# Splitting the first attention's weight load, keys ahead of queries on TensorE, and expert loads released by the fourth masked head instead of the second

## The chip, the cores and the metric

The kernel runs on the 8 cores of one Trainium2 chip. All cores run the same program, each on 4 of the 32 batch elements, that is 512 of 4096 rows of 128 numbers. The cores do not talk to each other. The metric is device time in microseconds (us) of the slowest core; the profile shows one execution, core by core. Each core has five engines with queues of their own: TensorE (PE in the profile, its weight loads PEld), VectorE (DVE), ScalarE (ACT), GpSimd (POOL) and SyncE (SP), which here only issues loads and stores. They wait for each other by semaphores.

## The reference, cut to what matters

```python
# per batch element: x and ctx are (128 rows, 128 columns), float32
x = x + attn_top32(layernorm(x), ctx)       # one head; per row keep the 32 largest of 128 scores
x = x + ffn(layernorm(x))                   # 64 scalars, each through 16 hidden relus
x = x + attn_16heads(layernorm(x), ctx)     # 16 heads of 64, gated by tanh(gate)
x = x + moe(layernorm(x))                   # 8 experts, best 2 per row, gelu, hidden 512

def attn_top32(xn, ctx):
    q = xn @ Wq.T + bq;  k = ctx @ Wk.T + bk;  v = ctx @ Wv.T + bv
    s = q @ k.T / sqrt(128)
    s = keep the 32 largest of each row, others -inf
    return softmax(s) @ v @ Wo.T + bo
```

## The kernel before, in words

A core holds its four batch elements ("heads" j = 0 to 3 below) as four 128x128 blocks side by side in `x`, and works on them in two pairs p = 0, 1 (256 columns). The program is written by hand, one instruction list per engine; each engine goes through its list strictly in the order written, so the order of the lines is the order of the work. `then_inc` raises a semaphore when an instruction ends, `wait_ge` holds the engine until it has reached a value.

The loads are all issued by SP, in the order of its list (L237 to L259): first `x`, `wa` (six 128x128 blocks side by side: identity, Wq, Wk, Wv, Wo and the bias of v), `ctxT`, `cols` (column vectors), `rows` and `wk` (the keys' weights of the third layer, 512 KB). Then SP waits at L248 until two masked heads of the first attention exist (`a_p`), and issues the rest in one go: the weights of expert 0 (`w1raw`, `w2raw`, L245 and L246), `wv` (L250, the values' weights of the third layer, 512 KB), experts 1 and 2, `wq`, and so on.

The first attention (names with A) on each engine:

- DVE takes the statistics of x, normalises it (`apply`, L901), then chooses: `choose(p)` (L925 to L950) finds the 32 largest scores of every row of a pair in four rounds of maximum and replacement and at the end writes the masked heads (L949), each of which raises `a_p` by one. After `choose(0)` and `choose(1)` come `update_a(0)` and `update_a(1)` (L952 to L965), then `apply` for the next layer.
- PE, L358 to L431: turns the normalised blocks (`turn_x`, L336, by a product with the identity), multiplies by Wk (`keys_a`, L363), by Wq (`queries_a`, L367), forms scores (`scores_a`, L375), folds Wv, Wo and the bias into one matrix (L386, L387), turns the masked heads (`turn_pa`, L399) and applies them (`attend`, L407).
- Between these, PE does sixteen `fill(f)` (L338 to L355), work of the third layer that needs only `ctxT`: keys for f = 0 to 7 (needs `wk`), values for f = 8 to 15 (needs `wv`; the wait stands in `fill(8)`). ACT copies each result out (`copy_fill`, L692). The order on PE from the end of the first attention on:

```python
            turn_pa(1)
            fill(6)
            attend(1)
            for f in range(7, 10):
                fill(f)

            win = rows[:, R_WIN * P:R_WIN * P + M]
            turn_x(1, 0, bank(TURN[0]))
            fill(10)
            turn_x(1, 1, bank(TURN[1]))
```

- `turn_x(1, .)` is the start of the second layer, on which everything later depends. Its first products are at L429, its sixteen hidden relus are shared: ten go through ACT (L772) and PE with diagonal matrices `diag` (L436), six through DVE with a bias `biasB` (L984 to L998).
- POOL builds `diag` (L274) from the identity and `cols`, adds biases to x (L297), and splits each expert's weights into two 16-bit halves (`split_expert`, L279 to L291) as they land.
- ACT evaluates square roots, copies and exponentials in the order of its list (L698 to L787), and loads a function table for the exponential and back for the root (L681).

Of the kernel before, what the change touches and what calls it, by code (L numbers as in the profile page):

```python
# [21 lines left out]
ALU = mybir.AluOpType  # L22
# [4 lines left out]
P = 128  # L27
B = 32
J = B // CORES
# [4 lines left out]
JP = J // 2  # L34
# [44 lines left out]
def build(nc, t, out):  # L79
    with ExitStack() as ctx:  # L80
# [6 lines left out]
        def blk(a, j, n=1):  # L87
            return a[:, P * j:P * (j + n)]
# [13 lines left out]
        w1raw = sb("w1raw", [P, E, HID])  # L102
        w2raw = sb("w2raw", [P, E, HID])
        ident = blk(wa, A_ID)

        stats = sb("stats", [P, J, 6])
        mv = sb("mv", [P, J, 2])
# [73 lines left out]
        def bank(b):  # L181
            return ps[:, b, :]

        def pair(a, p):
# [11 lines left out]
        L1, L2, GT, LOGITS, TURN_D = (0, 1, 2, 3), (4, 5), 6, 7, (1, 7)  # L196


        ld_x, ld_ctx, ld_wa, ld_rows, ld_cols, ld_b2e, ld_wk, ld_wv, ld_wq, ld_wo = map(sem, (
            "ld_x", "ld_ctx", "ld_wa", "ld_rows", "ld_cols", "ld_b2e", "ld_wk", "ld_wv", "ld_wq", "ld_wo"))  # L200
        ld_e = [sem(f"ld_e{e}") for e in range(E)]
        stored = sem("stored")

# [5 lines left out]
            "a_setup", "a_wvo", "bias_a", "a_k", "a_kc", "a_q", "a_qc", "a_v", "a_vc", "a_s", "a_sc"))  # L209
        a_max, a_neg, a_exp, a_p, a_t, a_tc, a_o, x_a = map(sem, ("a_max", "a_neg", "a_exp", "a_p", "a_t", "a_tc", "a_o", "x_a"))  # L210

        b_c1, b_diag, b_s, b_r, b_mac, b_g, b_o, bias_b, x_b = map(sem, (
            "b_c1", "b_diag", "b_s", "b_r", "b_mac", "b_g", "b_o", "bias_b", "x_b"))

        f_mm, f_copy, q_mm, q_copy, q_copy0, q_mm1, q_copy1, tg_ok = map(sem, ("f_mm", "f_copy", "q_mm", "q_copy", "q_copy0", "q_mm1", "q_copy1", "tg_ok"))
        c_s, c_max, c_exp, c_rec, c_norm, c_t, c_tc, c_pv, c_o, c_out, bias_c, x_c = map(sem, (
# [18 lines left out]
        @block.sync  # L235
        def _(sp):
            sp.dma_start(x[:, :], t["x"]).then_inc(ld_x, 16)  # L237
            sp.dma_start(wa[:, :], t["wa"]).then_inc(ld_wa, 16)
            sp.dma_start(ctxT[:, :], t["ctxT"]).then_inc(ld_ctx, 16)
            sp.dma_start(cols[:, :], t["cols"]).then_inc(ld_cols, 16)  # L240
            sp.dma_start(rows[:, :], t["rows"]).then_inc(ld_rows, 16)
            sp.dma_start(wk[:, :], t["wk"]).then_inc(ld_wk, 16)

            def load_expert(e):
                sp.dma_start(w1raw[:, e, :], t["w1"][e]).then_inc(ld_e[e], 16)  # L245
                sp.dma_start(w2raw[:, e, :], t["w2"][e]).then_inc(ld_e[e], 16)  # L246

            sp.wait_ge(a_p, JP)  # L248
            load_expert(0)
            sp.dma_start(wv[:, :], t["wv"]).then_inc(ld_wv, 16)  # L250
            for e in range(1, 3):
                load_expert(e)
            sp.dma_start(wq[:, :], t["wq"]).then_inc(ld_wq, 16)
            for e in range(3, 6):
                load_expert(e)
            sp.dma_start(wo[:, :, :], t["wo"]).then_inc(ld_wo, 16)
            for e in range(6, E):
                load_expert(e)
            sp.dma_start(b2e[:, :], t["b2e"]).then_inc(ld_b2e, 16)  # L259
            for j in range(J):  # L260

                sp.wait_ge(d_comb, JP * (E * (j // JP) + E - 1) + j % JP + 1)
                sp.dma_start(out[:, P * j:P * (j + 1)], blk(acc, j)).then_inc(stored, 16)
            sp.wait_ge(stored, 16 * J)


        @block.gpsimd
        def _(pool):
            own = Own(pool, pool_own)
            pool.memset(eps[:, 0:1], LN_EPS)  # L270
            pool.memset(eps[:, 1:2], LN_EPS * LN_EPS).then_inc(eps_ok, 1)
            pool.wait_ge(ld_wa, 16)
            pool.wait_ge(ld_cols, 16)
            pool.tensor_tensor(diag[:, :, :], ident.unsqueeze(1).to_broadcast([P, PE_H, P]),  # L274
                               cols[:, C_W2:C_W2 + PE_H].unsqueeze(2).to_broadcast([P, PE_H, P]),
                               ALU.mult).then_inc(b_diag, 1)


            def split_expert(e):  # L279
                w1, w2 = w1raw[:, e, :], w2raw[:, e, :]  # L280
                pool.wait_ge(ld_e[e], 32)
                one = own.did(pool.tensor_scalar(w1, w1, float(W1SCALE), 0.0, ALU.mult, ALU.add))  # L282
                two = own.did(pool.tensor_scalar(w2, w2, float(W2SCALE), 0.0, ALU.mult, ALU.add))
                own.after(one)
                three = own.did(pool.tensor_scalar(w1hi[:, e, :], w1, 1.0, 0.0, ALU.mult, ALU.add))
                own.after(two)
                four = own.did(pool.tensor_scalar(w2hi[:, e, :], w2, 1.0, 0.0, ALU.mult, ALU.add))
                own.after(three)
                pool.tensor_tensor(w1lo[:, e, :], w1, w1hi[:, e, :], ALU.subtract)  # L289
                own.after(four)  # L290
                pool.tensor_tensor(w2lo[:, e, :], w2, w2hi[:, e, :], ALU.subtract).then_inc(e_split, 1)  # L291

            def add_bias(bias, normed, mark):

                pool.wait_ge(xn_ok, normed)
                xv = x[:, :].rearrange("p (j d) -> p j d", j=J)
                pool.tensor_tensor(xv, xv, bias.unsqueeze(1).to_broadcast([P, J, P]), ALU.add).then_inc(mark, 1)  # L297

            pool.wait_ge(ld_rows, 16)
            pool.wait_ge(a_wvo, 1)  # L300
            own.did(pool.tensor_tensor(boA[:, :], blk(wvo, 1), blk(rows, R_BO), ALU.add))
            own.after()
            add_bias(boA[:, :], J, bias_a)
            for e in range(E_A):
                split_expert(e)

            add_bias(blk(rows, R_BOUT), 2 * J, bias_b)
            for e in range(E_A, E_B):
                split_expert(e)
            pool.wait_ge(tg_ok, 1)  # L310
            own.did(pool.tensor_scalar(boC[:, :], blk(rows, R_BC), tgate[:, 0:1], 0.0, ALU.mult, ALU.add))

            pool.wait_ge(xn_ok, 3 * J)
            for e in range(E_B, E_C):
                split_expert(e)
            for u in range(2 * UNITS):
                if u == 4:
                    own.after()
                    add_bias(boC[:, :], 3 * J, bias_c)

                pool.wait_ge(c_rec, u + 1)
                pv = pr[:, u % 4, :].rearrange("p (a n) -> p a n", n=P)
                pool.tensor_tensor(pv, pv, prec[:, u % 4, :].unsqueeze(2).to_broadcast([P, 4, P]),  # L323
                                   ALU.mult).then_inc(c_norm, 1)
            for e in range(E_C, E):
                split_expert(e)
# [3 lines left out]
        def _(pe):  # L330
            def turn_x(n, p, b):

                for i in range(JP):
                    j = JP * p + i
                    pe.wait_ge(xn_ok, J * n + j + 1)
                    pe.transpose(blk(b, i), blk(xn, j), ident).then_inc(turned, 1)  # L336
# [19 lines left out]


            pe.wait_ge(ld_wa, 16)  # L358
            turn_x(0, 0, bank(TURN[0]))
            pe.wait_ge(ld_ctx, 16)  # L360

            def keys_a(p):
                pe.matmul(bank(KA[p])[:, 0:HALF], blk(wa, A_WK), pair(ctxT, p), start=True, stop=True).then_inc(a_k, 1)  # L363

            def queries_a(p):
                pe.wait_ge(xT_ok, p + 1)
                pe.matmul(bank(QA[p])[:, 0:HALF], blk(wa, A_WQ), pair(x32, p), start=True, stop=True).then_inc(a_q, 1)  # L367

            def scores_a(p):

                pe.wait_ge(a_kc, p + 1)
                pe.wait_ge(a_qc, p + 1)
                for i in range(JP):
                    j = JP * p + i
                    ins = pe.matmul(blk(bank(SA[p]), i), blk(qA, j), blk(kA, j), start=True, stop=True)  # L375
                ins.then_inc(a_s, 1)

            keys_a(0)
            turn_x(0, 1, bank(TURN[1]))
            queries_a(0)  # L380
            keys_a(1)
            scores_a(0)
            queries_a(1)
            fill(0)
            scores_a(1)
            pe.matmul(blk(bank(SETUP), 0), blk(wa, A_WV), blk(wa, A_WO), start=True, stop=True)  # L386
            pe.matmul(blk(bank(SETUP), 1), blk(wa, A_BV), blk(wa, A_WO), start=True, stop=True).then_inc(a_setup, 1)  # L387
            fill(1)
# [289 lines left out]
        def _(act):  # L678
# [15 lines left out]
            def copy_x(n, p):  # L694
                act.wait_ge(turned, J * n + JP * (p + 1))
                act.activation(pair(x32, p), bank(TURN[p])[:, 0:HALF], ACT.Copy).then_inc(xT_ok, 1)
# [15 lines left out]
            def copy_sa(p):  # L712
                act.wait_ge(a_s, p + 1)
                act.activation(pair(sA, p), bank(SA[p])[:, 0:HALF], ACT.Copy, scale=SCALE_A).then_inc(a_sc, 1)

            copy_x(0, 0)
            copy_ka(0)
            copy_x(0, 1)
            copy_qa(0)
            copy_ka(1)  # L720
            copy_sa(0)
            copy_qa(1)
            table(ACT.Exp)
            copy_sa(1)
            act.wait_ge(a_setup, 1)
# [145 lines left out]
        def _(dve):  # L871
# [46 lines left out]
            own.did(dve.scalar_tensor_tensor(wc1[:, :], c1[:, mine], 1.0, cols[:, C_W2 + PE_H:C_W2 + INNER], ALU.mult, ALU.mult,  # L918
                                             accum_out=sumwc[:, 0:1]))
            own.after()  # L920
            own.did(dve.tensor_tensor(biasB[:, 0:1], sumwc[:, 0:1], cols[:, C_B2:C_B2 + 1], ALU.add))


            def choose(p):
# [57 lines left out]
            def scale_h(k):  # L982
                h = PE_H + k
                scaled[k] = own.did(dve.tensor_scalar(hinge(k), bank(SB_DVE)[:, 0:HALF], cols[:, C_W1 + h:C_W1 + h + 1],  # L984
                                                      negc1[:, k:k + 1], ALU.mult, ALU.max))

            scale_h(0)
            for k in range(DVE_H):
                if k + 1 < DVE_H:
# [324 lines left out]
```

## Time and profile before

| | us |
|---|---|
| three runs | 142.4, 142.2, 141.87; median 142.2 |
| the profiled execution, its own time | 142.37 |
| span of its slowest core (core 3), first to last instruction | 140.5 |
| spans of its cores 0 to 7 | 140.4, 139.5, 139.6, 140.5, 140.0, 139.9, 138.7, 140.4 |

The own time of the profiled execution is 1.87 us longer than its slowest span; that part lies ahead of the first instruction and behind the last. In the profile an instruction group has a start (us from the span's start), a duration, the engine, the line, the operation, and in brackets how long its engine was idle before it and what ended that. The landing time of a load is from its issue until its semaphore is complete. The views below are of core 3, the slowest, and of core 0, which ends 0.1 us ahead of it; single rows of core 5.

### The profile page before, as it was taken

Reading aid. Unit: us, or ns where it says so; the run is one execution under the profiler, and the core shown is the slowest. Engines: PE = TensorE matmul, PEld = TensorE weight load, DVE = VectorE, ACT = ScalarE, POOL = GpSimd, SP = SyncE. Lnnn points to the kernel's source line nnn. Section 1 sums busy time; section 2 is a strip of 40 time slices with the busy share of each in tenths; the row PEclk is TensorE's granted clock in tenths of the full one; section 3 lists DMA queues with packets and bytes.
Section 4 is the critical chain, followed back from the end, with each engine's and each line's share of the span. In section 5 each row is a group of like instructions: output and inputs, shape, how many; then the busy total and the mean of one; then the engine's idle time right before and its main releaser. Section 6 shows DMA issues by size and latency. Waiting matters only on the chain.

```text
span 140.5 us, 3215 instructions; the slowest of 8 cores (138.7 to 140.5 us)
## 1 busy us (share of the span) xinstructions
PE 123.2 (88%) x1136; PEld 94.9 (68%) x1136; DVE 104.5 (74%) x308; ACT 102.2 (73%) x290; POOL 65.8 (47%) x76
## 2 busy tenths in 40 slices
PE   0199998879999999899997799988859999999993
PEld 0067544346446687698795588868756999989992
DVE  0775995769561798657769993999999986956683
ACT  4146997668387784789775778996736899997960
POOL 0060407799809377534442479999993000000000
PEclk9999999999999999999999999999986999999999
DMA  4950099999300000000000000000000000100001
GB/s 111 198 211 0 0 272 292 312 321 331 125 0 0 0 0 7 0 0 7 2 0 0 5 0 0 0 5 0 0 0 7 0 5 0 37 5 2 0 5 37
DMA packets 4208, 8.07 MB, mean 57 GB/s; under 512 B 600, under 2 KB 1120, under 8 KB 4192
## 3 DMA queue, kind: packets, MB, share of 16 engines
q1 hardware_dynamic: 4192, 7.86, 18.8%
q8 instruction: 9, 0.15, 0.4%
q14 instruction: 7, 0.06, 0.2%
HBM read 7.60 MB, written 0.26 MB: 56 GB/s over the span
## 4 chain that ended last, share of the span: by engine, by line
PE 53%; DVE 21%; ACT 12%; issue 6%; DMA 4%; POOL 1%; SPq 1%; DVEq 0%
ACT pr L800 5%; DMA ctxT_sb<-ctxT 4%; PE ps L584 4%; PE ps L355 4%; PE ps L585 4%; PE ps L586 4%; DVE kT L1170 4%; PE ps L436 3%; PE ps L540 3%; PE ps L494 3%; PE ps L542 3%; PE ps L541 3%; PE ps L535 3%; PE ps L473 3%; PE ps L505 3%
## 5 line engine op out<-in xcount | busy, mean ns | idle before, releaser
L800 ACT ACTIVATE pr<-ps,nmax 128x128 f32<-128x128 f32 x64 | 22.8, 379 | 9.5 <-DVE nmax L1027 9.5
L323 POOL TENSOR_TENSOR pr<-pr,prec 128x512 f32<-128x512 f32 x16 | 16.6, 1040 | 18.7 <-DVE prec L1035 18.7
L849 ACT ACTIVATE kT<-ps,cols_sb 128x256 f32<-128x256 f32 x44 | 17.6, 476 | 5.8 <-PE ps L542 5.5
L584 PE MATMUL ps<-w2hi,kT 128*128 128x128 f16 x88 | 15.5, 220 | 3.1 <-DVE vA L1186 2.1
L540 PE MATMUL ps<-xhi,w1hi 128*128 128x256 f16 x64 | 18.0, 282 | 0.0
L541 PE MATMUL ps<-xlo,w1hi 128*128 128x256 f16 x64 | 18.0, 282 | 0.0
L542 PE MATMUL ps<-xhi,w1lo 128*128 128x256 f16 x64 | 18.0, 282 | 0.0
L1170 DVE TENSOR_TENSOR kT<-kT 128x1024 f16<-128x1024 f32 x10 | 12.7, 1269 | 4.0 <-ACT kT L863 3.9
L586 PE MATMUL ps<-w2hi,kT 128*128 128x128 f16 x88 | 15.6, 221 | 0.0
L585 PE MATMUL ps<-w2lo,kT 128*128 128x128 f16 x88 | 15.5, 221 | 0.0
L800 ACT ACTIVATION_READ_ACCUMULATOR pr<-ps,nmax 128x1 f32 x64 | 14.0, 218 | 0.0
L1027 DVE TENSOR_REDUCE nmax<-ps 128x4 f32<-128x512 f32 x16 | 10.6, 681 | 3.7 <-PE ps L494 3.7
L505 PE MATMUL ps<-wa_sb,pr 128*128 128x128 f32 x64 | 10.3, 283 | 2.3 <-POOL pr L323 2.3
L863 ACT ACTIVATE kT<-kT 128x1024 f16<-128x1024 f32 x11 | 11.6, 1055 | 0.7
L584 PEld LDWEIGHTS ps<-w2hi,kT 128*128 128x128 f16 x88 | 8.7, 99 | 4.2 <-ACT vC L863 2.3
L1042 DVE COPY pts<-ps 128x512 f32<-128x512 f32 x16 | 10.9, 678 | 0.4 <-PE ps L505 0.3
L291 POOL TENSOR_TENSOR w2lo<-w2raw,w2hi 128x512 f16<-128x512 f32 x8 | 10.4, 1296 | 0.0
L289 POOL TENSOR_TENSOR w1lo<-w1raw,w1hi 128x512 f16<-128x512 f32 x8 | 10.2, 1276 | 0.0
L336 PE MATMUL ps<-wa_sb,xn 128*128 128x128 f32 x16 | 4.1, 326 | 7.0 <-DMA wa_sb<-wa 6.3
L505 PEld LDWEIGHTS ps<-wa_sb,pr 128*128 128x128 f32 x64 | 6.9, 140 | 4.7 <-POOL pr L323 3.8
L282 POOL TENSOR_SCALAR w1raw<-w1raw 128x512 f32<-128x512 f32 x8 | 6.0, 750 | 8.6 <-DMA w2raw<-w 4.8
L494 PE MATMUL ps<-kT,qT 64*128 64x128 f32 x128 | 9.3, 285 | 0.0
(145 smaller groups left out, 341.4 us busy)
## 6 DMA issues: line engine op xcount, KB each, us to landing
w1raw<-w SPq DMA_DIRECT2D x8, 256.0 KB, 7.5
w2raw<-w SPq DMA_DIRECT2D x8, 256.0 KB, 7.9
wk_sb<-wk SPq DMA_DIRECT2D x1, 512.0 KB, 7.4
wv_sb<-wv SPq DMA_DIRECT2D x1, 512.0 KB, 5.6
wq_sb<-wq SPq DMA_DIRECT2D x1, 512.0 KB, 6.8
wo_sb<-wo SPq DMA_DIRECT2D x1, 512.0 KB, 9.6
wa_sb<-wa SPq DMA_DIRECT2D x1, 384.0 KB, 5.1
rows_sb<-rows SPq DMA_DIRECT2D x1, 320.0 KB, 6.6
```

The lines of the kernel that those rows point to most:

```text
L323: pool.tensor_tensor(pv, pv, prec[:, u % 4, :].unsqueeze(2).to_broadcast([P, 4, P]), ALU.mult).then_inc(c_norm, 1)
L494: ins = pe.matmul(blk(bank(2 * (n % 2) + e), a), qT[r, 4 * g + a, P * j:P * (j + 1)], kT[r, 4 * g + a, P * j:P * (j + 1)], start=True, sto ...
L505: ins = pe.transpose(blk(bank(PT[u % 2]), a), blk(pr[:, u % 4, :], a), ident)
L540: pe.matmul(dst, wh, ah, start=True, stop=False)
L541: pe.matmul(dst, wh, al, start=False, stop=False)
L542: return pe.matmul(dst, wl, ah, start=False, stop=True)
L584: pe.matmul(result(s, i), hh, w2hi[:, e, w], start=(c == 0), stop=False)
L585: pe.matmul(result(s, i), hh, w2lo[:, e, w], start=False, stop=False)
L586: ins = pe.matmul(result(s, i), hl, w2hi[:, e, w], start=False, stop=(c == HC - 1))
L800: ins = act.activation(blk(pr[:, u % 4, :], a), blk(bank(u % 4), a), ACT.Exp, scale=-1.0, bias=nmax[:, u % 4, a:a + 1], accum_out=psums[:, ...
L849: act.activation(hid[s % 3][:, c, :], bank(L1[c])[:, 0:HALF], ACT.Gelu, scale=1.0 / W1SCALE, bias=cols[:, C_MB1 + k:C_MB1 + k + 1]).then_i ...
L1170: dve.tensor_tensor(hlo[s % 3], hid[s % 3], hhi[s % 3], ALU.subtract).then_inc(d_hlo, 1)
```

## The change

`wa` is loaded in two halves of three blocks: identity, Wq and Wk where the whole stood, and Wv, Wo and the bias (semaphore `ld_wa2`) behind `wk`, which now goes ahead of `rows`. PE waits for the first half and `ctxT` before anything, makes the keys of a pair ahead of turning that pair, and makes both pairs' queries ahead of both pairs' scores; ACT copies in the matching order. PE waits for the second half at L386. POOL's `diag` now also waits for DVE's `biasB`. And SP waits for four masked heads instead of two before it issues the expert loads, `wv` and all behind them.

```diff
+        WA_1 = A_WV * P
...
-            sp.dma_start(wa[:, :], t["wa"]).then_inc(ld_wa, 16)
+            sp.dma_start(wa[:, 0:WA_1], t["wa"][:, 0:WA_1]).then_inc(ld_wa, 16)
             sp.dma_start(ctxT[:, :], t["ctxT"]).then_inc(ld_ctx, 16)
             sp.dma_start(cols[:, :], t["cols"]).then_inc(ld_cols, 16)
+            sp.dma_start(wk[:, :], t["wk"]).then_inc(ld_wk, 16)
+            sp.dma_start(wa[:, WA_1:], t["wa"][:, WA_1:]).then_inc(ld_wa2, 16)
             sp.dma_start(rows[:, :], t["rows"]).then_inc(ld_rows, 16)
-            sp.dma_start(wk[:, :], t["wk"]).then_inc(ld_wk, 16)
...
-            sp.wait_ge(a_p, JP)
+            sp.wait_ge(a_p, J)
             load_expert(0)
             sp.dma_start(wv[:, :], t["wv"]).then_inc(ld_wv, 16)
...
             pool.wait_ge(ld_wa, 16)
             pool.wait_ge(ld_cols, 16)
+            pool.wait_ge(b_bias, 1)
             pool.tensor_tensor(diag[:, :, :], ident.unsqueeze(1).to_broadcast([P, PE_H, P]),
...
             pe.wait_ge(ld_wa, 16)
-            turn_x(0, 0, bank(TURN[0]))
             pe.wait_ge(ld_ctx, 16)
...
             keys_a(0)
+            turn_x(0, 0, bank(TURN[0]))
+            keys_a(1)
             turn_x(0, 1, bank(TURN[1]))
             queries_a(0)
-            keys_a(1)
+            queries_a(1)
             scores_a(0)
-            queries_a(1)
+            scores_a(1)
             fill(0)
-            scores_a(1)
+            pe.wait_ge(ld_wa2, 16)
             pe.matmul(blk(bank(SETUP), 0), blk(wa, A_WV), blk(wa, A_WO), start=True, stop=True)
...
+            copy_ka(0)
             copy_x(0, 0)
-            copy_ka(0)
+            copy_ka(1)
             copy_x(0, 1)
             copy_qa(0)
-            copy_ka(1)
+            copy_qa(1)
             copy_sa(0)
-            copy_qa(1)
             table(ACT.Exp)
             copy_sa(1)
...
-            own.did(dve.tensor_tensor(biasB[:, 0:1], sumwc[:, 0:1], cols[:, C_B2:C_B2 + 1], ALU.add))
+            dve.tensor_tensor(biasB[:, 0:1], sumwc[:, 0:1], cols[:, C_B2:C_B2 + 1], ALU.add).then_inc(b_bias, 1)
...
+            dve.wait_ge(b_bias, 1)
             scale_h(0)
```

## Rows read from the trace of the kernel before

**Rows 1.** The page's first line.
```profile
span 140.5 us, 3215 instructions; the slowest of 8 cores (138.7 to 140.5 us)
```

**Rows 2.** Spans by core (mean granted clock of TensorE behind).
```profile
core 0: 140.4 us, clock 1.000
```

**Rows 3.** Chain of waits, core 3, first attention: start us, us, what.
```profile
7.34 1.22 PE ps L363 x2
8.56 0.43 PE ps L336 x2
8.98 0.85 PE ps L367 x2
9.84 0.85 PE ps L363 x2
10.69 1.00 PE ps L375 x4
11.69 0.86 PE ps L367 x2
```

**Rows 4.** Core 0, DVE in order of time: start us, us, engine, line.
```profile
12.50 0.49 DVE L934 MAX8 top<-sA 128x8 f32<-128x128 f32 x2 [1.82 <-ACT sA L714]
...
16.78 0.08 DVE L949 DVE_READ_ACCUMULATOR maskedA<-work,ps 128x1 f32 x1
...
20.83 0.08 DVE L949 DVE_READ_ACCUMULATOR maskedA<-work,ps 128x1 f32 x1
```

**Rows 5.** Core 0, SP's queue in order of time.
```profile
16.89 0.33 SPq L245 DMA_DIRECT2D w1raw<-w  x1
17.74 0.43 SPq L250 DMA_DIRECT2D wv_sb<-wv  x1
```

**Rows 6.** Core 0, loads: size, us from issue to landing.
```profile
wv_sb<-wv SPq DMA_DIRECT2D x1, 512.0 KB, 6.9
```

**Rows 7.** Core 0, PE in order of time.
```profile
23.61 1.02 PE L352 MATMUL ps<-ctxT_sb,wk_sb 128*128 128x512 f32 x2
24.69 1.98 PE L355 MATMUL ps<-wv_sb,ctxT_sb 128*128 128x512 f32 x4
26.51 0.38 PE L336 MATMUL ps<-wa_sb,xn 128*128 128x128 f32 x2
```

**Rows 8.** Core 5, PE in order of time.
```profile
24.17 1.98 PE L355 MATMUL ps<-wv_sb,ctxT_sb 128*128 128x512 f32 x4 [0.41 <-DMA wv_sb<-wv]
```

**Rows 9.** Core 3 by stretches: engines' busy us, PEclk, DMA share, GB/s.
```profile
4.00:6.00 2.00, 0.00 (x0) 0.00 (x0) 1.75 (x11) 0.60 (x2) 0.00 (x0) 1.00 0.88 149
...
7.00:8.00 1.00, 0.68 (x3) 0.58 (x3) 0.27 (x2) 0.25 (x1) 0.13 (x1) 1.00 1.03 349
...
10.00:12.00 2.00, 2.00 (x8) 1.44 (x7) 0.45 (x4) 1.10 (x3) 0.19 (x1) 1.00 0.00 0
```

**Rows 10.** Core 3, PE in the last stage, in order of time.
```profile
103.49 0.22 PE L584 MATMUL ps<-w2hi,kT 128*128 128x128 f16 x1 [2.06 <-DVE vA L1186]
...
105.05 0.42 PE L540 MATMUL ps<-xhi,w1hi 128*128 128x256 f16 x1
```

**Rows 11.** Core 3 by stretches, the same stage.
```profile
104.00:105.00 1.00, 1.00 (x18) 1.00 (x16) 1.00 (x2) 0.00 (x0) 1.00 (x2) 0.78 0.00 0
...
107.00:108.00 1.00, 0.82 (x4) 0.28 (x2) 1.00 (x5) 0.67 (x3) 0.00 (x0) 0.51 0.00 0
```

**Rows 12.** Core 0, PE, the same stage.
```profile
103.33 0.22 PE L584 MATMUL ps<-w2hi,kT 128*128 128x128 f16 x1 [2.07 <-DVE vA L1186]
...
104.67 0.27 PE L540 MATMUL ps<-xhi,w1hi 128*128 128x256 f16 x1
```

**Rows 13.** Core 3, POOL in order of time: its first large instruction.
```profile
7.87 2.32 POOL L274 TENSOR_TENSOR diag<-wa_sb,cols_sb 128x1280 f32<-128x1280 f32 x1 [7.00 <-DMA cols_sb<-cols]
```

**Rows 14.** Core 3, the eight loads of w1raw.
```profile
DMA to landing us min/median/max: 3.3/7.5/10.4
```

**Rows 15.** Core 3, DVE in order of time: the second pair's update.
```profile
23.54 0.61 DVE L961 SCALAR_TENSOR_TENSOR x_res<-ps,rA,x_res 128x128 f32<-128x128 f32 x2 [1.41 <-issue]
```

More of the change, by code:

```diff
@@ L196, in build @@
         L1, L2, GT, LOGITS, TURN_D = (0, 1, 2, 3), (4, 5), 6, 7, (1, 7)
-        ld_x, ld_ctx, ld_wa, ld_rows, ld_cols, ld_b2e, ld_wk, ld_wv, ld_wq, ld_wo = map(sem, (
-            "ld_x", "ld_ctx", "ld_wa", "ld_rows", "ld_cols", "ld_b2e", "ld_wk", "ld_wv", "ld_wq", "ld_wo"))
+        ld_x, ld_ctx, ld_wa, ld_wa2, ld_rows, ld_cols, ld_b2e, ld_wk, ld_wv, ld_wq, ld_wo = map(sem, (
+            "ld_x", "ld_ctx", "ld_wa", "ld_wa2", "ld_rows", "ld_cols", "ld_b2e", "ld_wk", "ld_wv", "ld_wq", "ld_wo"))
         ld_e = [sem(f"ld_e{e}") for e in range(E)]
@@ L210, in build @@
         a_max, a_neg, a_exp, a_p, a_t, a_tc, a_o, x_a = map(sem, ("a_max", "a_neg", "a_exp", "a_p", "a_t", "a_tc", "a_o", "x_a"))
-        b_c1, b_diag, b_s, b_r, b_mac, b_g, b_o, bias_b, x_b = map(sem, (
-            "b_c1", "b_diag", "b_s", "b_r", "b_mac", "b_g", "b_o", "bias_b", "x_b"))
+        b_c1, b_bias, b_diag, b_s, b_r, b_mac, b_g, b_o, bias_b, x_b = map(sem, (
+            "b_c1", "b_bias", "b_diag", "b_s", "b_r", "b_mac", "b_g", "b_o", "bias_b", "x_b"))
         f_mm, f_copy, q_mm, q_copy, q_copy0, q_mm1, q_copy1, tg_ok = map(sem, ("f_mm", "f_copy", "q_mm", "q_copy", "q_copy0", "q_mm1", "q_copy1", "tg_ok"))
```

## The prediction, made before the changed kernel ran

> **What bounds the kernel now.** I read the page first, then the spans by core, the chain of waits, and then the first 30 us engine by engine in order of time, because all parts of the change lie there. The slowest core's span is 140.5 us [rows 1], core 0's is 140.4 [rows 2]; the execution's own time is 142.37 us, so 1.87 us lie around the span, and the median of the runs, 142.2, is 0.17 us below this execution. Everything behind the first attention hangs on x, and x passes from layer to layer on a single path, so a delay at the start of the second layer is kept to the end.
>
> The first attention has a front and a tail. In the front PE is the path: keys, turning, queries, keys, scores follow each other without a hole from 7.34 us to 11.69 [rows 3], behind the landing of `ctxT`. When the first pair's scores are copied, DVE starts choosing, at 12.50 on core 0, has two masked heads at 16.86 and all four at 20.91 [rows 4]: 8.41 us, without a hole.
>
> The tail has a second string, which the reader should follow through three views. SP wakes at the second masked head and issues expert 0 at 16.89 and `wv` at 17.74 [rows 5], 0.85 us later. `wv` lands 6.9 us after its issue [rows 6], at 24.64. PE's `fill(7)` starts at 23.61 and `fill(8)`, the first that needs `wv`, at 24.69 [rows 7]: 0.05 us behind the landing. So the load is not early at all; on core 5 the row says it outright, PE stood 0.41 us for `wv` [rows 8]. And PE takes its list in order: `fill(8)` and `fill(9)` stand ahead of `turn_x(1, 0)`, which starts the second layer at 26.51, 1.82 us behind `fill(8)` [rows 7].
>
> **The change, part by part.**
>
> *First half of wa.* 192 KB (196.6 thousand bytes) fewer go ahead of `ctxT`. At the 149 GB/s of the stretch in which `wa` lands that is 1.32 us, at the 349 GB/s right behind it 0.56 us [rows 9]; I take 0.75, nearer to the second, because the first stretch holds the start of the transfers.
>
> *Keys ahead of turning, queries ahead of scores.* Turning the first pair stood ahead of `ctxT`'s landing and was free; it now stands behind the first keys and costs 0.43 us, as the other turning does [rows 3]. The second pair's queries stood behind the first scores and now stand ahead of them: 0.86 us [rows 3]. The second pair's keys were on the path before and stay on it. Between `ctxT` and the first choice PE's list therefore grows by 0.43 + 0.86 = 1.29 us. Together with the earlier landing the choice starts 1.29 - 0.75 = 0.54 us later (ends: 1.29 - 1.32 = 0.03 earlier, 1.29 - 0.56 = 0.73 later). ACT's copies in the new order each have their product ready when their turn comes, and cost nothing on this path.
>
> *Second half of wa, wk ahead of rows, diag later.* No bytes move on any queue between 10 and 12 us [rows 9], so all first loads have landed ahead of the products that need `wk` and the second half, which stand behind the scores (12 us and later); `rows` is used later still. `diag` is built at 7.87 in 2.32 us [rows 13] and is needed in the second layer, beyond 26.51; that is its cover, and a delay of a few tenths behind `biasB` is lost in it. DVE's new wait for `biasB` is fulfilled long before. All of this: 0. If the cover of the second half failed, PE would stand between the scores and the fold, and the values, not the choice, would be late.
>
> *The loads held back.* SP waits for the fourth masked head instead of the second. Behind that wait on SP stands every later load: expert 0, `wv`, and the rest. From the second to the fourth head are 20.91 - 16.86 = 4.05 us [rows 4]. With the 0.54 of the front the release moves by 4.59 us. `wv` keeps the same two issues ahead of it and the same amount of data on the same empty queue, so it lands 4.59 later, at 29.23 on core 0, and PE, which comes to `fill(8)` at about 24.7, stands there. `fill(8)` starts at 29.28, `turn_x(1, 0)` 1.82 behind it at 31.10 instead of 26.51: +4.59 (ends +4.02 and +4.78). Nothing else can use the hole, since PE's list is fixed, and what DVE or ACT gain in the tail ends in the same wait. The loads behind `wv` and the products that need them move by the same amount, so none of them becomes a new wait; POOL's splitting of expert 0 moves too and still precedes its use by most of the kernel.
>
> The Trainium skill speaks against this part: "DMA: Bandwidth & Descriptors", section Rules for kernel authors, advises to issue a load early, compute, and wait for it late. Its section on the anatomy of a DMA gives for another issuing path about 2.0 us plus the bytes at 436 GB/s; for the 1.05 MB up to the end of `wv` that is an estimate of 4.4 us from the first issue. Core 0's rows give 24.64 - 16.89 = 7.75 us [rows 5, 6], so the trace does not agree. By the page's figure the landing would be at 21.48 + 4.4 = 25.9, the delay 1.2 us and the time near 143.4.
>
> *TensorE's clock behind the hole.* PE stands from about 24.6 to 29.28, some 4.6 us. In the last stage PE stands 2.06 us on core 3 for DVE's sum, and behind it the granted clock falls: 0.78 over 104 to 105 us, then the lower of its two levels, 1.2 instead of 2.4 GHz, to just before 108 (0.51) [rows 10, 11]; the products there take 0.42 us instead of the 0.27 that core 0 shows after a hole of 2.07 us [rows 10, 12]. So a hole of 2 us lowers the clock on some cores and not on others; one more than twice as long, on all eight cores, very likely does on those that end last. The price: 0.22 / 0.50 = 0.44 us of the first stretch plus nearly 3 us, 3.4 us at half speed, which is 1.7 us of PE work not done. Here the stretch falls on `fill(8)` to the second layer's first products, where PE is the path, so I count 1.7 (ends: 0 if the clock holds or falls only while PE stands; 3.4 for a second such stretch).
>
> "TensorE: Matmul & The Clock Gate", in the Trainium skill, section Why this matters for your kernels, warns against idle gaps between bursts of matmuls, since the array then falls back to half rate; the rows of core 3 agree, those of core 0 show that a gap of 2 us need not do it.
>
> *Sum.* Core 0: 140.4 + 4.59 + 1.7 = 146.69; plus 1.87 around the span, 148.56; less the 0.17 to the median, **148.4 us**.
>
> **The rivals.**
>
> A. *The wait without the clock.* Core 0's own last stage speaks for it [rows 12], the length of the hole against it. 148.4 - 1.7 = 146.7 us.
>
> B. *The loads land faster than before.* The fastest load of `w1raw` took 3.3 us [rows 14]; if all of expert 0 and `wv` behaved like this, the other 768 KB (786 thousand bytes) following at 349 GB/s [rows 9] in 2.25 us, `wv` would land 5.55 us behind the release, at 27.0, and the delay would be 27.1 - 24.7 = 2.4 us, with less of a hole: 142.2 + 2.3 = 144.5 us. Against it: the 7.75 of core 0, when the queue was just as empty.
>
> C. *Faster.* DVE stands 1.41 us ahead of the second pair's update at 23.54 [rows 15], for what ACT and PE have to do first. ACT's table load, at the head of that work, stood behind the second queries, which end at 11.69 + 0.86 = 12.55 [rows 3]; it now stands behind the first scores, which end between 11.66 and 12.42 (11.69 with the ends of the front's shift), so up to 0.89 us earlier. If `wv` were there when PE wants it, this would reach the end: 142.2 - 0.9 = 141.3 us. The point that decides is a landing of `wv` within about 2.4 us of its issue (22.33 to 24.7 on core 0); the trace has 6.9. So only if PE did not in fact stand in order at `fill(8)`.
>
> D. *No change.* The hole is there, and later waits swallow it. Against it: x is handed on by PE, and the products behind the hole are the same in number. 142.2 us.
>
> **How the numbers follow.** What a measurement of this kernel can tell from no change is about 0.5%, 0.7 us. My forecast, wait and clock, 0.60; A 0.23; B 0.08; C 0.05; D 0.04. Slower by over 0.5%: 0.60 + 0.23 + 0.08 = 0.91; within: 0.04; faster: 0.05. The range: upwards, 140.4 + 4.78 + 3.4 + 1.87 - 0.17 = 150.3, of which I leave out the last tenths: 150.1. Downwards, A with the front at its lower end is 140.4 + 4.02 + 1.87 - 0.17 = 146.1; B at 144.5, C and D are left out with 0.17 together, and half of the way to B is taken in for landings that vary between cores: 145.5.
>
> **What would show it.** `ctxT` lands about 0.75 us earlier and DVE's first maximum (L934) starts about 0.5 us later; expert 0's issue stands behind the last L949; PE's row for L355 shows idle time of 4 to 5 us released by `wv`; `turn_x(1, 0)` starts 4 to 5 us later on core 0; the matmuls right behind the hole show a granted clock near 0.50; from the second layer on all rows are the old ones, moved. I am wrong if L355 shows no such idle time; if the landing of `wv` shrinks to less than 5 us (B); or if the hole is there and L429 follows it at full clock (A).

## The result, and the profile after

The changed kernel takes 148.58 us in the median of four runs (147.97 to 149.9), the kernel before, timed beside it, 142.3 (four runs, 141.87 to 143.72): the ratio is 1.0428, 95% interval 1.0365 to 1.0492. It is slower by 4.3%, about 6.3 us. The profiled execution took 148.37 us. Of the experiments' runs below, one of the first and four each of the last two had a die at a lower granted clock; medians and ratios leave them out.

First the page's first line, and two lines of the spans by core, to be held against [rows 1, 2].

```profile
span 146.6 us, 3216 instructions; the slowest of 8 cores (143.9 to 146.6 us)
core 0: 145.9 us, clock 0.988
core 3: 146.6 us, clock 0.977
```

Core 0 is 5.5 us longer than before, core 3, which again ends last, 6.1 us. The chain of waits of core 3 shows where they sit (start us, us, what; before: [rows 3]).

```profile
1.65 4.97 DMA ctxT_sb<-ctxT
6.75 1.19 PE ps L365 x2
7.94 0.43 PE ps L339 x2
8.37 0.85 PE ps L365 x2
9.22 0.43 PE ps L339 x2
9.65 0.78 PE ps L369 x2
10.45 0.48 ACT qA L714
11.07 0.70 PE ps L377 x4
11.79 0.39 ACT sA L718
12.21 0.48 DVE top L938 x2
...
20.41 0.33 SPq L247
21.25 6.69 DMA wv_sb<-wv
27.98 3.78 PE ps L358 x4
31.76 0.43 PE ps L339 x2
32.19 1.71 PE ps L358 x2
33.90 0.37 PE ps L339 x2
34.27 1.68 PE ps L433 x7
35.98 0.57 ACT hidB L776
36.68 4.71 PE ps L440 x20
```

The lines are numbered 2 to 4 higher than before (L358 is the values' part of `fill`, L339 `turn_x`, L433 the second layer's first products, L440 its products with `diag`). The chain now leaves the choice at its last masked head, goes through SP to the load of `wv`, and comes back to PE at `fill(8)`. In the kernel before, core 3's products with `diag` (L436 there) stood at 30.62; here they stand at 36.68, 6.06 later, and the span is 6.1 longer: in sum nothing behind that point costs or gives anything, it is only moved.

How the 5.5 us of core 0 come together is read in four views of that core. DVE, SP's queue and the landing of `wv` [rows 4 to 6]:

```profile
13.06 0.49 DVE L938 MAX8 top<-sA 128x8 f32<-128x128 f32 x2 [4.24 <-ACT sA L718]
...
21.16 0.08 DVE L953 DVE_READ_ACCUMULATOR maskedA<-work,ps 128x1 f32 x1
```

```profile
21.27 0.33 SPq L247 DMA_DIRECT2D w1raw<-w  x1
22.11 0.43 SPq L252 DMA_DIRECT2D wv_sb<-wv  x1
wv_sb<-wv SPq DMA_DIRECT2D x1, 512.0 KB, 6.3
```

SP issues expert 0 at 21.27 instead of 16.89: +4.38. The load of `wv` then takes 6.3 us instead of 6.9. PE in order of time [rows 7], and the stretches of the same core (us, PE, PEld, DVE, ACT and POOL busy, granted clock, DMA share, GB/s):

```profile
23.24 1.02 PE L355 MATMUL ps<-ctxT_sb,wk_sb 128*128 128x512 f32 x2
28.43 2.96 PE L358 MATMUL ps<-wv_sb,ctxT_sb 128*128 128x512 f32 x4 [4.17 <-DMA wv_sb<-wv]
31.19 0.64 PE L339 MATMUL ps<-wa_sb,xn 128*128 128x128 f32 x2
...
33.33 1.89 PE L433 MATMUL ps<-x,rows_sb 128*64 128x256 f32 x8
```

```profile
28.00:29.00 1.00, 0.57 (x2) 0.33 (x3) 0.00 (x0) 0.00 (x0) 1.00 (x2) 1.00 1.10 309
29.00:30.00 1.00, 1.00 (x3) 0.49 (x2) 0.00 (x0) 0.28 (x1) 1.00 (x2) 0.65 0.99 289
30.00:32.00 2.00, 2.00 (x5) 0.99 (x4) 0.00 (x0) 0.89 (x3) 2.00 (x3) 0.50 1.01 351
32.00:33.00 1.00, 1.00 (x2) 0.23 (x1) 0.00 (x0) 0.30 (x2) 1.00 (x3) 0.64 1.05 330
33.00:34.00 1.00, 1.00 (x6) 0.61 (x5) 0.00 (x0) 0.78 (x2) 1.00 (x2) 1.00 0.87 268
```

PE stands 4.17 us for `wv`, and `fill(8)` starts at 28.43 instead of 24.69: +3.74. From 29 to 33 us the granted clock falls to its lower level and comes back: 0.35 + 2 x 0.50 + 0.36 = 1.71 us of work not done. From `fill(8)` to the second layer's first product it was 3.21 us (24.69 to 27.90); now it is 4.90 (28.43 to 33.33): +1.69. The two make 5.43 of the 5.5 us.

Core 3 paid more in the second term. PE of core 3 and its stretches:

```profile
27.98 3.78 PE L358 MATMUL ps<-wv_sb,ctxT_sb 128*128 128x512 f32 x4 [4.58 <-DMA wv_sb<-wv]
...
34.20 1.74 PE L433 MATMUL ps<-x,rows_sb 128*64 128x256 f32 x8
```

```profile
27.00:28.00 1.00, 0.01 (x1) 0.02 (x1) 0.00 (x0) 0.00 (x0) 1.00 (x3) 0.63 1.23 305
28.00:30.00 2.00, 2.00 (x3) 0.96 (x4) 0.00 (x0) 0.00 (x0) 2.00 (x3) 0.50 0.96 330
30.00:32.00 2.00, 2.00 (x6) 0.85 (x5) 0.00 (x0) 0.80 (x2) 2.00 (x3) 0.50 1.03 323
32.00:34.00 2.00, 2.00 (x5) 0.77 (x4) 0.00 (x0) 0.74 (x3) 2.00 (x5) 0.50 1.00 291
34.00:35.00 1.00, 1.00 (x7) 0.61 (x6) 0.00 (x0) 0.81 (x2) 1.00 (x1) 0.96 1.07 371
```

`fill(8)` is 3.84 later than before (24.14), L433 is 6.22 later (27.98): +2.38 between them. The clock was already low at the end of the hole and stayed at 0.50 until 34.0. The 6.02 us from 27.98 at half pace are 3.01 us of work not done. Of these 0.63 do not count: before, core 3 took 3.84 us from `fill(8)` to the second layer's first product where core 0 took 3.21, because PE stood for DVE's `xn` at 26.64; that wait is gone, and 3.01 - 0.63 = 2.38.

Core 3 is the exception. On the other seven cores `fill(8)` to the second layer's first product takes 4.69 to 4.91 us, 1.48 to 1.70 over the 3.21. `fill(8)` itself moves by 2.59 to 4.89 us, 3.88 in the mean of the eight.

### The profile page after: what moved, and what is told of

It is laid out like the page before. It is cut to its first block, busy times and chain, and to the rows that moved or that the text cites. A ratio compares the mean times of both kernels' runs of the same rounds, so it can differ in the third digit from the quotient of the medians.

```text
span 146.6 us, 3216 instructions; the slowest of 8 cores (143.9 to 146.6 us)
## 1 busy us (share of the span) xinstructions
PE 123.6 (84%) x1136; PEld 94.5 (64%) x1136; DVE 101.6 (69%) x308; ACT 101.5 (69%) x290; POOL 65.7 (45%) x76
## 4 chain that ended last, share of the span: by engine, by line
PE 53%; DVE 24%; DMA 8%; ACT 7%; issue 5%; SPq 1%; POOL 1%; DVEq 0%
PE ps L358 7%; ACT pr L804 5%; DMA wv_sb<-wv 5%; PE ps L588 4%; PE ps L590 4%; PE ps L589 4%; DVE kT L1175 4%; DMA ctxT_sb<-ctxT 3%; PE ps L440 3%; PE ps L544 3%; PE ps L498 3%; PE ps L545 3%; PE ps L546 3%; PE ps L539 3%; PE ps L477 3%
## 5 line engine op out<-in xcount | busy, mean ns | idle before, releaser
L588 PE MATMUL ps<-w2hi,kT 128*128 128x128 f16 x88 | 15.3, 219 | 3.1 <-DVE vA L1191 2.1
L544 PE MATMUL ps<-xhi,w1hi 128*128 128x256 f16 x64 | 17.4, 272 | 0.0
L545 PE MATMUL ps<-xlo,w1hi 128*128 128x256 f16 x64 | 17.4, 273 | 0.0
L546 PE MATMUL ps<-xhi,w1lo 128*128 128x256 f16 x64 | 17.4, 273 | 0.0
L590 PE MATMUL ps<-w2hi,kT 128*128 128x128 f16 x88 | 15.3, 219 | 0.0
L358 PE MATMUL ps<-wv_sb,ctxT_sb 128*128 128x512 f32 x16 | 10.7, 789 | 4.6 <-DMA wv_sb<-wv 4.6
L696 ACT ACTIVATE vC<-ps 128x512 f32<-128x512 f32 x8 | 4.8, 597 | 11.3 <-PE ps L358 11.2
L988 DVE TENSOR_SCALAR ps<-ps,cols_sb,negc 128x256 f32<-128x256 f32 x6 | 3.2, 546 | 9.9 <-PE ps L433 9.9
```

Of the source, the lines that this page charges most:

```text
L358: pe.matmul(b, blk(ctxT, j), wv[:, N * half:N * (half + 1)], start=True, stop=True).then_inc(f_mm, 1)
L544: pe.matmul(dst, wh, ah, start=True, stop=False)
L545: pe.matmul(dst, wh, al, start=False, stop=False)
L546: return pe.matmul(dst, wl, ah, start=False, stop=True)
L588: pe.matmul(result(s, i), hh, w2hi[:, e, w], start=(c == 0), stop=False)
L590: ins = pe.matmul(result(s, i), hl, w2hi[:, e, w], start=False, stop=(c == HC - 1))
```

## Experiments

The first four kernels were timed beside the kernel before at 142.49 us, the last four at 142.53. "After" in the edits is the changed kernel, "before" the one before.

**The release alone taken back** (after, edited):

```diff
-            sp.wait_ge(a_p, J)
+            sp.wait_ge(a_p, JP)
```

> The changed kernel with one number put back: SP again waits for the second masked head before it issues expert 0, wv and the rest. Theory (the loss comes from the held release, through wv and fill(8)): the idle time ahead of L358 falls from 4.2 us (core 0) to under 0.5, the granted clock stays near 1.00 from 24 to 35 us, and the time is back at that of the kernel before, 142.3 us, or up to 0.9 us below it, because ACT's table load for the exponential starts 0.9 us earlier on core 3 (12.19 for 13.07): 141.4 to 142.3. Rival (the new order of the front costs by itself, as the 0.54 us of the prediction): 142.8 or more.

142.67 us, ratio 1.002 (0.9995 to 1.0045): no difference from before that can be told, and between the theory and the rival. So the whole loss hangs on that number. The other edits did not gain either. PE of the slowest core, core 1, and one of its stretches:

```profile
25.01 1.98 PE L358 MATMUL ps<-wv_sb,ctxT_sb 128*128 128x512 f32 x4 [1.32 <-DMA wv_sb<-wv]
26.00:28.00 2.00, 2.00 (x8) 0.94 (x7) 0.00 (x0) 1.47 (x3) 1.98 (x3) 1.00 0.99 314
```

What the front gives ends in the wait for `wv`: in the mean of the cores DVE normalises for the second layer 0.52 us earlier than before (24.33 against 24.85), but that layer's first products start only 0.05 earlier (27.35 against 27.40). Seven cores wait for `wv`, core 0 0.28 us, under the 0.5 expected, core 1 the longest; its load took 7.5 us from issue to landing, and 6.3 before. Behind this hole of 1.32 us the clock stays at 1.00, and the values take 1.98 us, as before.

**The release alone moved** (before, edited):

```diff
-            sp.wait_ge(a_p, JP)
+            sp.wait_ge(a_p, J)
```

> The kernel before with one number changed: SP waits for the fourth masked head. Theory: the whole loss is here, 148 to 149 us, with 4 to 5 us of idle time ahead of L355's fill(8) and a granted clock of 0.50 behind it. Rival (the front contributes a part of the loss): below 147.

148.18 us, ratio 1.0411 (1.0364 to 1.0457): the whole loss from one changed constant. Core 0's PE and stretches (the profiled execution, 146.82 us, is the shortest of the four):

```profile
27.61 3.35 PE L355 MATMUL ps<-wv_sb,ctxT_sb 128*128 128x512 f32 x4 [3.56 <-DMA wv_sb<-wv]
...
28.00:29.00 1.00, 1.00 (x2) 0.33 (x1) 0.00 (x0) 0.00 (x0) 1.00 (x2) 0.54 0.95 264
29.00:31.00 2.00, 2.00 (x5) 0.81 (x4) 0.00 (x0) 0.60 (x2) 2.00 (x3) 0.50 1.09 382
```

The same kind of hole, though 2.71 to 3.88 us over the cores and not 4 to 5, and the same half clock: on six cores `fill(8)` to the second layer's first product takes 4.90 or 4.91 us. Not on every core: on cores 2 and 6 (holes of 2.71 and 3.64 us) it took 3.21, and the values behind the hole still 1.98 us.

**The clock apart from the wait** (after, with eight more products between `fill(7)` and `fill(8)`, whose results nothing reads):

```diff
-            for f in range(7, 10):
-                fill(f)
+            fill(7)
+            for _ in range(8):
+                pe.matmul(bank(1)[:, HALF:N], ident, ctxT[:, 0:HALF], start=True, stop=True)
+            for f in range(8, 10):
+                fill(f)
```

> The changed kernel with eight extra products (identity by ctxT, 256 columns, into an unused part of a bank that nothing reads) between fill(7) and fill(8), so that PE works for about 3.5 us of the hole while wv is still on its way. Theory (wait and clock both count): fill(8) starts at the same time behind the release, the granted clock stays at 1.00 behind it, turn_x(1, 0) follows 1.8 us behind fill(8) rather than 2.8 to 3.8, and the time falls by 1.5 to 2.5 us to 146 to 147. Rival (the wait alone counts, the clock is hidden elsewhere): 148.5, unchanged.

146.42 us, ratio 1.0256 (1.0212 to 1.03): 2.2 us less than the changed kernel, by more work. PE of the slowest core, core 6, and a stretch of it (the profiled execution, 147.19 us, is the longest of the four):

```profile
23.93 3.62 PE L425 MATMUL ps<-ctxT_sb,wa_sb 128*128 128x256 f32 x16
28.11 1.98 PE L358 MATMUL ps<-wv_sb,ctxT_sb 128*128 128x512 f32 x4 [0.56 <-DMA wv_sb<-wv]
29.93 0.38 PE L339 MATMUL ps<-wa_sb,xn 128*128 128x128 f32 x2
29.00:30.00 1.00, 1.00 (x4) 0.39 (x3) 0.00 (x0) 0.60 (x1) 1.00 (x2) 1.00 1.42 348
```

The load still lands as late as before, but PE is at work until 0.56 us ahead of it, the clock stays at 1.00, and `turn_x(1, 0)` follows `fill(8)` by 1.82 us as it did in the kernel before. On all eight cores the values keep their pace. What is left, 3.9 us over the kernel before, is the wait alone: `fill(8)` starts 3.90 us later than there in the mean of the cores (27.91 against 24.01).

**`wv` ahead of the wait** (after, only the expert weights and what follows them held to the fourth head):

```diff
             sp.dma_start(rows[:, :], t["rows"]).then_inc(ld_rows, 16)
+            sp.dma_start(wv[:, :], t["wv"]).then_inc(ld_wv, 16)
...
             load_expert(0)
-            sp.dma_start(wv[:, :], t["wv"]).then_inc(ld_wv, 16)
```

> The changed kernel with wv's load moved ahead of SP's wait, right behind rows; the experts, wq and wo stay held back to the fourth masked head. Theory (what costs is wv late, not the held experts): no hole ahead of fill(8), 141.0 to 142.3 us. Rival (holding the experts back costs too, because POOL splits them later and meets DVE's normalisations, or because the transfers bunch): 143 or more.

143.19 us, ratio 1.0052 (1.0027 to 1.0077). The hole is gone: on core 3 `fill(8)` starts at 24.21 with no idle time. But the expected time did not come; the rival's did, a loss of 0.5%. DVE's and POOL's rows of core 3 at the third layer's normalisation:

```profile
38.48 2.66 DVE L905 TENSOR_SCALAR xn<-x_res,mv,rstd 128x128 f32<-128x128 f32 x2
...
38.45 1.15 POOL L292 TENSOR_TENSOR w1lo<-w1raw,w1hi 128x512 f16<-128x512 f32 x1
39.56 1.15 POOL L294 TENSOR_TENSOR w2lo<-w2raw,w2hi 128x512 f16<-128x512 f32 x1
```

Two normalising instructions, 0.60 us together on every core of the kernel before, last 2.66 us; the first alone lasts 2.33, until POOL has finished both of its subtractions. On the other cores this pair takes 0.72 to 2.26. Holding the experts moved POOL's splitting under DVE's path. In the changed kernel the two miss each other, because the normalisation itself has moved: on core 3 it starts at 45.12, and POOL is through at 41.15.

**`wv` ahead, and the release at the second head** (the edit above with `JP`), to test that reading:

```diff
             sp.dma_start(rows[:, :], t["rows"]).then_inc(ld_rows, 16)
+            sp.dma_start(wv[:, :], t["wv"]).then_inc(ld_wv, 16)
...
-            sp.wait_ge(a_p, J)
+            sp.wait_ge(a_p, JP)
             load_expert(0)
-            sp.dma_start(wv[:, :], t["wv"]).then_inc(ld_wv, 16)
```

> The changed kernel with wv ahead of SP's wait and the experts released by the second masked head. Theory (holding the experts to the fourth head made POOL meet the third layer's normalisation, which cost the kernel with wv ahead and held experts 1.7 us there): the first L905 pair of the third layer is back at 0.60 us on every core, no wait for wv, and the time is 141.3 to 142.2, under the 143.2 of the held experts. Rival (the loss with wv ahead came from the transfers themselves): 143 again.

141.95 us, ratio 0.9962 (0.9941 to 0.9984). PE does not stand for `wv`, and every pair of L905 in the third layer takes 0.60 us. So what the edit above lost hangs on the held experts.

**The load order alone** (before, with `wa` in two parts, `wk` ahead of `rows` and the wait for `ld_wa2`; old order on PE and ACT, release at the second head):

```diff
-            sp.dma_start(wa[:, :], t["wa"]).then_inc(ld_wa, 16)
+            sp.dma_start(wa[:, 0:WA_1], t["wa"][:, 0:WA_1]).then_inc(ld_wa, 16)
...
+            sp.dma_start(wk[:, :], t["wk"]).then_inc(ld_wk, 16)
+            sp.dma_start(wa[:, WA_1:], t["wa"][:, WA_1:]).then_inc(ld_wa2, 16)
             sp.dma_start(rows[:, :], t["rows"]).then_inc(ld_rows, 16)
-            sp.dma_start(wk[:, :], t["wk"]).then_inc(ld_wk, 16)
...
+            pe.wait_ge(ld_wa2, 16)
             pe.matmul(blk(bank(SETUP), 0), blk(wa, A_WV), blk(wa, A_WO), start=True, stop=True)
```

> The kernel before with the loads' part of the change alone: wa in two halves, wk ahead of rows, PE's wait for the second half; the old order on PE and ACT, the release at the second masked head. Theory (the front is worth what ctxT's landing gives, the rest of the tail follows): L934 starts 0.5 to 1.0 us earlier than in the kernel before, and the time falls by 0.3 to 0.8 us to 141.5 to 142.2, as long as wv, released as much earlier, still meets fill(8). Rival (the front is not on the path, the tail is set by wv's landing or by POOL): 142.3 to 142.6, no change.

142.22 us, ratio 0.9972 (0.9945 to 0.9999). A gain of 0.3%, hardly clear of noise. In the profiled execution, at 143.19 us the longest of its twelve, the choice starts 0.25 us earlier in the mean of the eight cores (11.73 against 11.98), not 0.5 to 1.0, and three cores wait for `wv` again (core 1 0.38 us, core 3 0.53, core 7 0.48).

**No hold at all** (after, `wv` behind `rows` and no wait on SP), and the same edit on the kernel of the load order alone, that is with the old order of keys and queries (its wait is for `JP`):

```diff
             sp.dma_start(rows[:, :], t["rows"]).then_inc(ld_rows, 16)
+            sp.dma_start(wv[:, :], t["wv"]).then_inc(ld_wv, 16)
...
-            sp.wait_ge(a_p, J)
             load_expert(0)
-            sp.dma_start(wv[:, :], t["wv"]).then_inc(ld_wv, 16)
```

> The changed kernel without SP's wait: wv right behind rows, then experts, wq and wo at once. Theory: wv is there long before fill(8), POOL splits expert 0 at about 16 to 21 us and so meets neither the second layer's normalisation (L905 at 24 to 26 us takes 0.60 for the pair on every core) nor the third's; 140.8 to 141.8 us. Rival (transfers and POOL's work during the choice slow DVE's maxima or ACT): the choice takes longer than 8.1 us and the time is 142.5 or more.

> The kernel before with wa in two halves, wk ahead of rows, and no wait on SP: wv right behind rows, then experts, wq and wo at once; the old order on PE and ACT. Against the run with the new order and no wait this tells what the order of keys and queries is worth. Theory (the new order starts the choice 0.5 us later but ACT's table load earlier; the second string is longer in the old order): within 0.5 us of the other, 140.8 to 142.0. Rival (the choice's start alone counts): 0.5 to 1 us faster than the other.

The first takes 141.84 us, ratio 0.9946 (0.9923 to 0.9969): the lowest ratio of all, about 0.5% below the kernel before. The second takes 142.11, ratio 0.9968 (0.994 to 0.9996), and can't be told from it, as its theory has it, though both lie just above their forecasts. Its choice starts 1.1 us earlier (mean 11.41 against 12.52), its second-layer normalisation only 0.38 earlier (24.17 against 24.55). POOL and DVE of core 5 in the first of the two:

```profile
17.43 0.63 POOL L284 TENSOR_SCALAR w1raw<-w1raw 128x512 f32<-128x512 f32 x1
20.87 1.17 POOL L293 TENSOR_TENSOR w2lo<-w2raw,w2hi 128x512 f16<-128x512 f32 x1
...
25.50 0.60 DVE L904 TENSOR_SCALAR xn<-x_res,mv,rstd 128x128 f32<-128x128 f32 x2
```

Released at once, expert 0 is split between 17.4 and 22.0 on this core, during the choice, and DVE's normalisations for the second and third layer keep their 0.60 us a pair on all eight cores of both kernels.

## Why the prediction came out, step by step

**The time and the main mechanism were right; two terms were off, in opposite directions.** 148.4 us was forecast, 148.58 measured, but on the core that ends last the wait was smaller (3.84 against 4.59 us) and the clock dearer (2.38 against 1.7) than in the sum. That the two misses all but cancel, and the sum hits within 0.2 us, is luck.

- *The release is the change* (4.59 us forecast): right in cause. One constant brings the whole loss and takes it away. In size it missed: in the mean of the cores SP's release moved by 4.20 us and `fill(8)` by 3.88; by 3.74 on core 0 and 3.84 on core 3.
- *The front's +0.54*: the choice starts 0.56 later on core 0 (12.50 to 13.06), but by other terms. The keys start 0.46 earlier (7.70 to 7.24), not 0.75, and from there to the choice it takes 5.82 instead of 4.80 us, +1.02 and not +1.29. Core 3 has 0.59 earlier (7.34 to 6.75) and +0.65, so its choice moves by 0.06 only. In the mean of the cores it is 0.58 earlier, +0.90 and +0.33. On core 3's chain the second queries lie partly beside ACT's copy of the first, and the scores take 0.70 instead of 1.00 us. The prices of [rows 3] come from a first stretch in which TensorE is slower than later (its numbers are in the last section), and they did not hold alike: all eight score products took 1.53 us on core 0 and 1.13 on core 3.
- *"8.41 us, without a hole"*: this failed. On core 0 the choice now takes 8.18 us (13.06 to 21.24). There was a hole: DVE's last replacement of the first pair ended at 16.21, and the first masked head (L949) started at 16.36. It waited for ACT's exponentials, which stood behind the table load; on core 3 that starts at 12.19 instead of 13.07. The first pair took 4.36 us on core 0 and the second 4.05 [rows 4], and this difference was the sign that I passed over. The release moved by 4.38 instead of 4.59.
- *The same 6.9 us from issue to landing*: right in the mean of the cores (6.5 before and after), not core by core: 6.3 on core 0, but 6.7 on core 3, where it had been 5.6. There `wv` had landed 1.15 us ahead of `fill(8)` before (17.39 + 5.6 = 22.99, against 24.14); that slack took up the longer landing. This spread between cores (from 1.0 shorter on core 2 to 1.1 longer on core 3) is as large as the largest term of the front measured above (1.02).
- *The clock*, 1.7 us: 1.69 on core 0, 2.38 on core 3, which set the time. The estimate from the last stage's stretch [rows 10, 11] held for seven of the eight cores (1.48 to 1.70); core 3 lies between it and the upper end, a second such stretch. The busy hole gives 2.2 us back. The Trainium skill, "TensorE: Matmul & The Clock Gate", section Why this matters for your kernels, warns of just such an idle gap ahead of a burst; cores 0 and 3 agree, and cores 2 and 6 of the moved release kept full rate behind 2.71 and 3.64 us.
- *Diag, second half of wa, wk ahead of rows, at nothing*: together with the whole front they cost nothing that can be told, by the release alone taken back (1.002); none was tried by itself.
- *POOL's splitting moves too*, at nothing: on six cores both of DVE's pairs for the second layer's normalisation now run beside it (0.95 to 1.50 us a pair where 0.60 is the least), but inside the hole, where that costs nothing. With the hole gone it had a price, at the third layer's normalisation, as the load of `wv` ahead of the wait shows.
- *Rivals.* A would have been the busy hole's 146.42, against its 146.7. B fell: landings shrank by 1.0 us at most (core 2), and grew on four cores. (Its sum should have ended with its own 2.4 us, at 144.6, and half of the way from 146.1 to 144.5 is 145.3, not the 145.5 of the range.) C's condition was made true by loading `wv` ahead with the release at the second head: 141.95 against its 141.3, a gain of 0.6 us where 0.9 was reckoned. D fell.

## What to carry to other kernels

Before a release is moved, list every load behind it on that queue and find the one with the least slack at its consumer: here 0.05 us on core 0, so that 3.74 of the 4.38 us of delay came through, and TensorE's half rate behind the hole added about half as much again (1.69). If such a hole can't be closed, products that nothing reads in it may be worth more than they cost (2.2 us here). And when a load is moved, look at what the engine that works it up will then run beside.

## What the runs showed of the hardware

A VectorE `tensor_scalar` from SBUF stood still while GpSimd's `tensor_tensor` ran: the pair that takes 0.60 us at its least took 2.66 with `wv` ahead of the wait, and 1.44 at 25.14 on core 3 of the kernel before. The same is seen at the start: DVE's L917 took 2.20 us in the kernel before, beside POOL's `diag`, and its counterpart L921 takes 0.17 in the changed one, where `diag` waits for `biasB`. DVE's replacements in the choice kept their 0.28 us beside the same POOL instructions (no hold at all, core 5). The Trainium skill's "GPSIMD Engine Reference", section 1. Specifications, says that the two engines share their way into SBUF and contend for it in some forms of VectorE's instructions; the rows agree, and show a wait to the end of GpSimd's instructions, over two of them in a row in the 2.33 us above.

The fall of TensorE's clock behind a hole varied: none behind 1.32 us on one core and behind 2.71 and 3.64 on two others, 3.4 us low after 4.17 on core 0 (twice the 1.71 us lost), some 6.8 us after 4.58 on core 3. What decides between cores stays open; the length of the hole alone does not: in the moved release 3.64 us cost nothing on core 6, 3.52 on core 7 cost 1.69. At the start of the program the column of the granted clock misleads: on core 0 of the kernel before, the same two products of L336 take 0.64 us at 8.71 and 0.38 at 26.51, with 1.00 shown at both. Not tried: `fill(8)` and `fill(9)` behind `turn_x(1, 1)` on TensorE, which would take `wv` off the path without moving a load.
